# 64 columns of edge records are written by SyncE, one DMA each, instead of by GpSimd's indirect scatter

## What was changed

The columns 464 to 527 of the second scatter are no longer scattered by GpSimd ahead of layer 0 (its loop goes from 33 to 29 turns of 16 columns). ScalarE copies their records and rows to two buffers in SBUF, SyncE stores those to DRAM (`sync_rec`, `sync_row`), and in layers 0, 1 and the first four rounds of layer 2 SyncE copies each record from `sync_rec` to its row of `slots2` by a DMA of its own, 72 bytes from DRAM to DRAM, with both addresses from registers. It does so behind the store of a tile: 28 records for each of the 44 tiles of the loop in each of the six phases (7392), and the other 800 behind the tiles outside the loop. The row numbers come by a DMA of 28 to SBUF, two tiles ahead, and from there four at a time into registers.

```diff
@@ -51,6 +51,13 @@
 LATE = 256
 LATE_LAYER, LATE_ROUND, LATE_LAST = 44, 34, 32
 assert 2 * LATE_LAYER + 4 * LATE_ROUND + LATE_LAST == LATE
+
+
+SYNC = 64
+SYNC_FROM = COLS - LATE - SYNC
+SYNC_PHASES = 6
+SYNC_TILE = 28
+LOOPED = range(3, TILES - 3)
 STATE = 2 * D
 GATES = 3 * STATE
 LN_EPS = 1e-5
@@ -174,7 +183,8 @@
         FIVE = 5
         SC_RING, SC_HALF = 16, 8
         SC_TURNS = C // SC_RING
-        NOW_TURNS = (C - LATE) // SC_RING
+        NOW_TURNS = SYNC_FROM // SC_RING
+        assert SYNC_FROM % SC_RING == 0
         key_i = [sb("dst_i", [L, C], I32), sb("src_i", [L, C], I32)]
         type_i = sb("type_i", [L, C], I32)
         key = [sb("dst_f", [L, C]), sb("src_f", [L, C])]
@@ -267,8 +279,16 @@
                 .then_inc(rec_in, 16)
             sp.wait_ge(late_made, 4)
             sp.dma_start(T["late"], late_all[:].rearrange("p c w -> p (c w)")).then_inc(late_out, 16)
+            sp.wait_ge(sync_made, 4)
+            sp.dma_start(T["sync_rec"].rearrange("(p c) w -> p (c w)", p=L),
+                         sync_all[:].rearrange("p c w -> p (c w)")).then_inc(sync_out, 16)
+            sp.dma_start(T["sync_row"][:, 0:L * SYNC].rearrange("a (p c) -> (a p) c", p=L), sync_row[:])\
+                .then_inc(sync_out, 16)
+            sp.dma_start(T["sync_row"][:, L * SYNC:L * SYNC + 2 * SYNC_TILE], sync_row[0:1, 0:2 * SYNC_TILE])\
+                .then_inc(sync_out, 16)
             sp.wait_ge(rec_in, 32)
             sp.wait_ge(late_out, 16)
+            sp.wait_ge(sync_out, 48)
 
         @block.gpsimd
         def _(pool):
@@ -335,6 +355,11 @@
                 act.copy(late_all[:, :, 1], lane[1][:, late]).then_inc(late_made, 1)
                 act.copy(late_all[:, :, 2:REC2], attr[:, late, :]).then_inc(late_made, 1)
                 act.copy(K["late_row"][:], row[1][:, late]).then_inc(late_made, 1)
+                cols = slice(SYNC_FROM, SYNC_FROM + SYNC)
+                act.copy(sync_all[:, :, 0].bitcast(I32), key[0][:, cols]).then_inc(sync_made, 1)
+                act.copy(sync_all[:, :, 1], lane[1][:, cols]).then_inc(sync_made, 1)
+                act.copy(sync_all[:, :, 2:REC2], attr[:, cols, :]).then_inc(sync_made, 1)
+                act.copy(sync_row[:], row[1][:, cols]).then_inc(sync_made, 1)
 
             act.wait_ge(rest_in, 96)
             act.wait_ge(rows_done, 1)
@@ -607,6 +632,67 @@
         self.at += n
 
 
+class SyncScatter:
+
+
+    def __init__(self, K, T):
+        self.K, self.T, self.at = K, T, 0
+        self.outside = SLOT * SYNC - SYNC_PHASES * len(LOOPED) * SYNC_TILE
+
+    def begin(self, sp, make):
+
+        self.row_in = [make("sync_row_in0"), make("sync_row_in1")]
+        self.put = [make("sync_put0"), make("sync_put1")]
+        self.passed = make("sync_passed")
+        self.count, self.start = [], []
+        for place in range(TILES):
+            n = SYNC_TILE
+            if place not in LOOPED:
+                n = min(self.outside, self.outside % SYNC_TILE or SYNC_TILE)
+                self.outside -= n
+            self.count.append(n)
+            self.start.append(self.at)
+            self.at += n
+        assert self.at <= SLOT * SYNC and self.outside >= 0
+        self.loads, self.sent = [0, 0], [0, 0]
+        self.first = [min(p for p in range(q, TILES, 2) if self.count[p]) for q in range(2)]
+        for q in range(2):
+            self.load(sp, self.start[self.first[q]], q)
+            self.loads[q] += 1
+
+    def load(self, sp, at, q):
+        rows = slice(q * SYNC_TILE, (q + 1) * SYNC_TILE)
+        sp.dma_start(self.K["sync_idx"][:, rows], self.T["sync_row"][:, bass.ds(at, SYNC_TILE)])\
+            .then_inc(self.row_in[q], 16)
+
+    def tile(self, nc, sp, turn, b):
+
+        q, place = 1 - b, turn.place_in_round(b)
+        if turn.first is None:
+            n, at = SYNC_TILE, (place - LOOPED.start) * SYNC_TILE + self.start[LOOPED.start]
+            nth = turn.i + ((b - 3 - self.first[q]) // 2 + 1)
+        else:
+            n, at, nth = self.count[place], self.start[place], (place - self.first[q]) // 2 + 1
+        if n == 0:
+            return
+        sp.wait_ge(self.row_in[q], nth * 16)
+        sp.sem_inc(self.passed, 1)
+        for k in range(0, n, 4):
+            rows = numbers_of(nc, sp, SPE, self.K["sync_idx"], q * SYNC_TILE + k, 4, SLOT * PITCH - 1)
+            for m, row in enumerate(rows):
+                sp.dma_start(self.T["slots2"][bass.ds(row, 1), :], self.T["sync_rec"][bass.ds(at + (k + m), 1), :])\
+                    .then_inc(self.put[q], 16)
+        if turn.first is None or place + 2 < TILES and self.count[place + 2]:
+            self.load(sp, at + (SYNC_TILE * 2 if turn.first is None else n + self.count[place + 1]), q)
+
+    def end(self, sp):
+
+        for q in range(2):
+            sp.wait_ge(self.put[q], 16 * sum(self.count[q::2]))
+            last = max(p for p in range(q, TILES, 2) if self.count[p])
+            sp.wait_ge(self.row_in[q], 16 * ((max(last, LOOPED.stop + (LOOPED.stop + q) % 2) - self.first[q]) // 2 + 1))
+
+
 def sum_half(pe, K, S, prod, turn, h, width, by_row, scaled=None):
 
     pe.wait_ge(S.onehot, turn.half(h + 1))
@@ -759,8 +846,11 @@
                         sp.wait_ge(rel_ok, turn.place(b, 1) * 2 + 2)
                         sp.dma_start(table[:, bass.ds(tile, 1), :].rearrange("p t f -> p (t f)"), relrow[:])\
                             .then_inc(stored, 16)
+                    if turn.has(b):
+                        records.tile(nc, sp, turn, b)
             turns(sp, 0, body)
             sp.wait_ge(stored, 16 * TILES)
+            records.end(sp)
 
         @block.gpsimd
         def _(pool):
...
@@ -1146,9 +1239,12 @@
                             sp.wait_ge(row_ok, turn.place(b) + 1)
                             sp.dma_start(into[:, bass.ds(tile, 1), :].rearrange("p t w -> p (t w)"), row[:, odd, :])\
                                 .then_inc(stored[odd], 16)
+                            records.tile(nc, sp, turn, b)
                 weight(rnd + 1)
                 late.load(sp, LATE_ROUND)
+                records.begin(sp, lambda n, rnd=rnd: sem(f"{n}_{rnd}"))
                 turns(sp, rnd, body, rounds)
+                records.end(sp)
 
             def last_body(turn):
                 for b in range(2):
```

More of the change, by code:

```diff
@@ L128, in tables @@
         late=dram("late", (SLOT, LATE * REC2)),
+        sync_rec=dram("sync_rec", (SLOT * SYNC, REC2)),
+        sync_row=dram("sync_row", (1, SLOT * SYNC + 2 * SYNC_TILE), I32),
         xcol=dram("xcol", (NODES, D)),
@@ L204, in sort_edges @@
         late_all = sb("late_all", [L, LATE, REC2])
+        sync_all, sync_row = sb("sync_all", [L, SYNC, REC2]), sb("sync_row", [L, SYNC], I32)
         row_stage = sb("row_stage", [L, SC_RING], I32)
@@ L217, in sort_edges @@
         late_made, late_out, rec_in = sem("late_made"), sem("late_out"), sem("rec_in")
+        sync_made, sync_out = sem("sync_made"), sem("sync_out")
         passed, issued = sem("passed"), sem("issued")
@@ L701, in scaled, with layer0 @@
         return dve.tensor_scalar(out, y, self.mean_var[:, 0:1], self.rstd[:], ALU.subtract, ALU.mult)
-def layer0(nc, K, T, late, x, w_l, b_l, w_r, rel_weight):
+def layer0(nc, K, T, late, records, x, w_l, b_l, w_r, rel_weight):
     c, sb, sem, bank = phase(nc, "l0")
@@ L752, in _ @@
             late.load(sp, LATE_LAYER)
+            records.begin(sp, sem)
             table = T["rel"].rearrange("(p t r) f -> p t (r f)", p=LANES, r=RELS)
@@ L945, in add_biases, with layer1 @@
         dve.tensor_copy(self.K["b_n"][:, 1, :], self.b_raw[1][:, 4:6])
-def layer1(nc, K, T, late, bias, w_ih, w_hh, b_ih, b_hh, l0_w, l1_w):
+def layer1(nc, K, T, late, records, bias, w_ih, w_hh, b_ih, b_hh, l0_w, l1_w):
     c, sb, sem, bank = phase(nc, "l1")
@@ L1074, in _, with layer2 @@
             gated.add_biases(dve)
-def layer2(nc, K, T, late, w, l0_b, l1_b, e_w1, e_b1, rounds):
+def layer2(nc, K, T, late, records, w, l0_b, l1_b, e_w1, e_b1, rounds):
     c, sb, sem, bank = phase(nc, "l2")
@@ L1758, in gnn @@
                 ("slot_tile2", [1, TILES], I32), ("slot_col2", [1, TILES], I32),
-                ("late_rec", [128, max(LATE_LAYER, LATE_ROUND), REC2]), ("late_row", [128, LATE], I32))
+                ("late_rec", [128, max(LATE_LAYER, LATE_ROUND), REC2]), ("late_row", [128, LATE], I32),
+                ("sync_idx", [1, 2 * SYNC_TILE], I32))
         constants(nc, K)
@@ L1769, in gnn @@
         late = Late(K, T, *sems("late_loaded", 1), *sems("late_scattered", 1))
+        records = SyncScatter(K, T)
         with ExitStack() as g:
@@ L1775, in gnn @@
             scoped(("onehot", [128, ONEHOTS, HALF, LANES]), ("rows", [128, RING, STATE]))
-            layer0(nc, K, T, late, x, L0_gnn_W_l, L0_gnn_b_l, L0_gnn_W_r, L1_gnn_weight)
+            layer0(nc, K, T, late, records, x, L0_gnn_W_l, L0_gnn_b_l, L0_gnn_W_r, L1_gnn_weight)
             scoped(("w_ih_t", [128, 2, GATES]), ("w_hh_t", [128, 2, GATES]), ("w_comb", [128, 2, GATES]),
```

(4 more changed lines are left out.)

## The computation

```python
x = ln(x + l2norm(segment_mean(x[src], dst) @ W_l + b_l + x @ W_r))               # layer 0
x = ln(x + relu(segment_sum(hw[edge_type, src] * edge_weight, dst) + bias))       # layer 1
h = pad(x)                                                                        # layer 2, 5 rounds
for Wl in W:
    m = h @ Wl
    h = gru(segment_sum(m[src], dst), h)
x = ln(x + mlp(cat(h, x)))
e = silu(cat(x[src], x[dst], edge_attr_16) @ eW1 + eb1)                           # layer 3
m = silu(e @ eW2 + eb2)
x = ln(x + x + silu(cat(x, segment_sum(m, src)) @ nW1 + nb1) @ nW2 + nb2)
```

## Where the time went without the edit

| | |
|---|---|
| median of 3 | 10790.04 us |
| the profiled execution | 10784.81 us, span 10783.0 us |
| GpSimd (POOL) busy | 8049.7 us, 75% |
| TensorE (PE) busy | 6254.1 us, 58% |
| VectorE (DVE) busy | 5467.4 us, 51% |
| ScalarE (ACT) busy | 2184.2 us, 20% |
| mean share of the DMA engines in use | 26.0% by GpSimd's queue, 3.5% by SyncE's |

### Profiler output for the unedited kernel

How to read it: one execution, slowest core, us unless ns; L and a number is a source line. 1 busy time by engine, 2 the same in 40 slices (tenths; PEclk the granted TensorE clock), 3 DMA queues, 4 the chain that set the end, 5 groups by cost and what they waited for, 6 DMA issues and landing times. The chain is left out here.

```text
span 10783.0 us, 159259 instructions
## 1 busy us (share of the span) xinstructions
PE 6254.1 (58%) x41988; PEld 5705.6 (53%) x41989; DVE 5467.4 (51%) x13530; ACT 2184.2 (20%) x6278; POOL 8049.7 (75%) x8248
## 2 busy tenths in 40 slices
PE   0000000455534445777677767776777688879998
PEld 0000000334333334777677767776777678768887
DVE  8886000444434443555455545554555456656666
ACT  0000000111123321111111111111111123325665
POOL 3777777777777777777777777777777777777776
PEclk9999999766655556988888878898888899989999
DMA  2000000222322224333433343334333433342223
GB/s 65 2 2 2 11 16 7 78 77 77 74 74 59 59 58 82 108 108 109 95 108 108 109 94 109 109 109 94 109 108 109 94 108 109 109 90 62 62 63 54
DMA packets 443278, 830.37 MB, mean 77 GB/s; under 512 B 179829, under 2 KB 260694, under 8 KB 442430
## 3 DMA queue, kind: packets, MB, share of 16 engines
q0 software_dynamic: 329728, 718.19, 26.0%
q1 hardware_dynamic: 113339, 109.86, 3.5%
HBM read 739.73 MB, written 87.77 MB: 77 GB/s over the span
## 5 line engine op out<-in xcount | busy, mean ns | idle before, releaser
L579 POOL DMA_INDIRECT rows<-state_table,rec x4160 | 4063.3, 977 | 1275.5 <-issue 1237.2
L650 DVE TENSOR_TENSOR agg<-agg,l_prod 128x250 f32 (+2 forms) x5824 | 2218.1, 381 | 3284.8 <-PE l_prod L627 1673.7
L627 PE MATMUL l_prod<-onehot,rows 128*128 128x125 f32 x16640 | 2536.4, 315 | 1217.2 <-DMA rows<-state_table,rec 606.3
L627 PEld LDWEIGHTS l_prod<-onehot,rows 128*128 128x128 f32 x16640 | 2358.5, 226 | 1354.6 <-DVE agg L650 1055.2
L624 PE MATMUL l_prod<-rows,onehot 128*125 128x130 f32 (+1 forms) x3328 | 756.5, 401 | 2120.6 <-DMA rows<-in_x_dram,rec 1550.3
L624 PEld LDWEIGHTS l_prod<-rows,onehot 128*125 128x125 f32 x3328 | 660.2, 295 | 2195.4 <-issue 1823.6
L296 POOL DMA_INDIRECT slots_table<-rec_stage,row_stage x784 | 824.7, 1052 | 382.4 <-issue 241.3
L633 DVE TENSOR_TENSOR onehot<-iota_row,rec 128x500 f32<-128x500 f32 x1465 | 988.3, 675 | 41.6 <-PEq L107 40.9
L1572 POOL DMA_INDIRECT l_gathered<-xcol_table,l_slots x832 | 797.8, 959 | 265.8 <-issue 252.9
L579 POOL DMA_INDIRECT rows<-in_x_dram,rec x832 | 800.4, 962 | 253.8 <-issue 248.0
L579 POOL DMA_INDIRECT rows<-rel_table,rec x832 | 793.4, 954 | 261.8 <-issue 226.4
(11 more groups left out here) (268 smaller groups left out, 8900.7 us busy)
## 6 DMA issues: line engine op xcount, KB each, us to landing
rows<-state_table,rec POOLq DMA_INDIRECT x4160
rel_table<-l_relrow SPq DMA_DIRECT2D x50, 500.0 KB
state_table<-l_row SPq DMA_DIRECT2D x200, 125.0 KB
slots_table<-rec_stage,row_stage POOLq DMA_INDIRECT x1312
rows<-in_x_dram,rec POOLq DMA_INDIRECT x832
rows<-rel_table,rec POOLq DMA_INDIRECT x832
l_gathered<-xcol_table,l_slots POOLq DMA_INDIRECT x832
slots_table<-fill SPq DMA_DIRECT2D x8, 936.0 KB
```

What stands on the lines that cost most here:

```text
L579: pool.indirect_dma_start(out=K["rows"][:, r, 0:width], out_offset=None, in_=table, in_offset=bass.IndirectOffsetOnAxis(ap=K["rec"][:, c, ...
L627: last = pe.matmul(p[:, s * SLOT:s * SLOT + LANES], K["rows"][:, r, s * D:(s + 1) * D], oh, start=True, stop=True)
L650: dve.tensor_tensor(into, into, of, ALU.add).then_inc(S.added, 1)
```

## Timing with the edit

| | before | after |
|---|---|---|
| median of 8 | 10786.24 us | 15529.91 us (15506.04 to 15555.82) |
| ratio to before | | 1.44, 95% interval 1.4383 to 1.4417 |
| span of the profiled execution | 10783.0 us | 15550.2 us |
| GpSimd busy | 8049.7 us | 8008.7 us |
| TensorE busy | 6254.1 us | 6304.0 us |

A forecast was written before the change was run, and what follows sets the result against it. GpSimd was taken to bound the sort's second scatter and the six phases before the change, SyncE the phases after it. 10790 - 82 + 504 gave about 11210 us, range 10705 to 12000 us.

The forecast's parts named there:

- 64 fewer scatters take 82 us off at the front: Second scatter at the sort's end, bound by GpSimd: 64 fewer issues of 1.28 us save 82 us, all on the path.
- SyncE becomes the pacer: In six phases, SyncE's work for a tile takes 22.5 us against GpSimd's turn of 20.5 us, so SyncE sets the pace.
- its lag piles up and is paid at the round's end: SyncE's lag of about 46 tiles, 92 us less 8, is paid in each of six phases: some 504 us.
- a record costs 0.62 us on SyncE: SyncE, per record: 0.30 us of issue plus 0.18 and 0.14 of address work; 17.4 us for 28.
- The address work: SyncE, per record: two computed addresses, taken as 0.18 plus 0.14 us beside the issue.
- seven loads of four row numbers cost 0.5 us each: SyncE's turn: seven row-number loads at about 0.5 us, the lower end of single loads, add 3.5 us.
- The tile's own instructions and the load of the next indices: SyncE's turn: the tile's own load and store take 1.1 us, the load of the next indices 0.5 us.
- the excess of a turn is paid for about 46 tiles: Six phases: 2.0 us a tile over about 46 tiles, less 8 us hidden at each phase's end; some 504 us.
- The case named for a short record: SyncE: a record under 0.54 us fits the turn, time about 10710 us; chance of faster by over 0.2%: 0.33.
- The case named for a longer record: SyncE: a record at 0.75 us instead would give about 12,200 us; no chance of its own was given.
- the share of the DMA queues is no term: DMA queues: busy for under a third of the span, so their time adds nothing to the forecast.

## Review

### Why the prediction was wrong

The main cause of the measured outcome: SyncE needs 0.76 us to issue one DMA of 72 bytes from DRAM to DRAM, and 1.045 us from one such record to the next. 28 of them make SyncE's turn for a tile 37.6 us. GpSimd's turn, 16 gathers of 1.28 us, is 20.5 us, and in six phases nearly every tile waits for the difference. With 18 zeros from a fixed place in SBUF as the source of each DMA, and nothing else changed, an issue takes 0.228 us and the kernel 10726.86 us instead of 15529.91.

- That 64 fewer scatters take 82 us off at the front: right. Layer 0's first gather starts at 1821.76 us instead of 1907.63 us, 85.9 us earlier.
- That SyncE becomes the pacer: right. It went from waiting for all 200 rows of four rounds of layer 2 to waiting for 8. That its lag piles up and is paid at the round's end: right only in part. The first gather of a round, which waited for nothing before, waits 160.01 us for a store, but of the 4576.3 us that GpSimd stood idle before layer 2's gathers 574.5 ended with a last store and 2648.5 with TensorE, inside the rounds. With 17 us too many in each turn the row buffers stay full, and every engine before SyncE is held to its pace. With half as many records, where the turn was 1.1 us too long, the lag did arrive at the round's end, 50 to 55 us of it.
- That a record costs 0.62 us on SyncE, with 0.30 us for the issue: this is the step that failed. The 0.30 us was taken from stores of 125 partitions of SBUF to DRAM, and the record's DMA has DRAM on both sides. It cost 1.045 us from start to start, 0.76 us of it issue, of which 0.355 us go with DRAM as the source of a DMA to DRAM and 0.155 us with the nine parts that the record went in. The address work, 0.32 us predicted, was 0.28 us.
- That seven loads of four row numbers cost 0.5 us each: too low. The single loads from which that was taken had a median of 0.599 us, and these took 0.80 us, 0.84 with what goes around them. The tile's own instructions and the load of the next indices took 2.4 us, 1.6 predicted. So the turn is 28 x (1.045 - 0.62) + 7 x (0.84 - 0.5) + (2.4 - 1.6) = 15 us longer than the 22.5 us predicted.
- That the excess of a turn is paid for about 46 tiles in each of six phases, less the 8 us that each phase's end can hide: right in size. With the measured turn, and with the 82 us saved at the front, it gives (37.6 - 20.5) x 46 x 6 - 48 - 82 = +4590 us; measured are +4744 us. The 154 us between them are not taken apart; 8192 / 28 = 293 turns carry records, and not 276, which alone would give about +4880.
- The case named for a short record, under 0.54 us and about 10710 us, is what the source in SBUF gave: 0.41 us for a record, and 10726.86 us. The case named for a longer record, 0.75 us and 12,200 us, stood outside the range. A turn that is over its budget grows the time by 276 us for each microsecond, so the range had to be wider on the slow side than the doubt in one issue suggested.
- That the share of the DMA queues is no term: the runs bear it out. With all 8192 DMAs going out from SBUF the loss was gone, with half of the change only 307 us were lost, and in the changed kernel the packets of SyncE's queue took 2.9% of the DMA engines' time.

What an issue on SyncE is made of, from the changed kernel and five variants of it, one execution each, with the same number of records:

| source, words | parts | computed addresses | issue, median | kernel |
|---|---|---|---|---|
| DRAM, 18 (the change) | 9 | 2 | 0.762 us | 15529.91 us |
| DRAM, 18, fixed row | 9 | 1 | 0.737 us | 14669.12 us |
| DRAM, 17 (the last word left out) | 1 | 2 | 0.607 us | 14277.09 us |
| DRAM, 17, fixed row | 1 | 1 | 0.583 us | 13395.55 us |
| SBUF, 18 (zeros) | 1 | 1 | 0.228 us | 10726.86 us |
| SBUF, 17 (zeros) | 1 | 1 | 0.228 us | 10697.17 us |

The terms add up: 0.155 us for nine parts instead of one, 0.025 us for the second address, 0.355 us for DRAM as the source. The change's trace shows nine packets of 8 bytes for each record, 18 in SyncE's queue when the completions are counted, against 2 with 17 words. The Trainium skill, "DMA: Bandwidth & Descriptors", section "Why a DMA increments its semaphore by 16 and not by 1", says that software can split a contiguous run by its largest factor up to 16, so that it spreads over the DMA engines. For 18 words that is nine, and for 17 one. These traces agree with it for DRAM to DRAM, while the 18 words from SBUF went as one packet of 72 bytes.

Shown is that with the target in DRAM a source in DRAM makes the issue long. A source in DRAM does not do so by itself: SyncE's load of the next 28 row numbers, from a computed address in DRAM to SBUF, had an issue of 0.263 us (median) in the changed kernel. So DRAM on both sides is what the long issues have in common. What SyncE does in those 0.355 us is not shown. Nor was the kernel measured with the records' real contents in SBUF. The runs above stored zeros, and left out the load of the contents and the wait before a buffer is used again; a version that loads them needs two buffers more, and a later tile of 1024 bytes a partition then found 320 bytes left in SBUF. So the 68 and 98 us by which these two single executions were faster than the kernel before are what such a version starts from, not what it would bring.

### What to carry to other kernels

Before work is moved to an idle engine, compute that engine's turn against the turn of the engine that paces, and take the cost of each issue from a DMA of the same kind: the same memories at both ends, and the same number of parts. Below the pacer's turn the moved work cost the kernel nothing here, and each microsecond above it was paid once for every tile of every phase. Many small copies from DRAM to DRAM are the dear kind for the engine that issues them, even when the DMA queues are nearly idle.

### What the runs showed of the hardware

- The issue of a short plain DMA on SyncE had a median of 0.228 us from SBUF to DRAM, and of 0.583 us from DRAM to DRAM with the same 17 words, the same target and no computed source. From DRAM to SBUF, 112 bytes from a computed address, it was 0.263 us.
- The spread of a record over nine parts cost the issuing engine 0.155 us, and the kernel was 1253 us faster without it and without the last word.
- A load of four numbers into SyncE's registers had a median of 0.557 us beside short stores from SBUF, 0.80 us beside DRAM-to-DRAM copies, and 0.977 us with half as many copies for each tile; the shortest was 0.46 us in all. The Trainium skill, "DMA: Bandwidth & Descriptors", section "Latency and other measured facts", puts the floor of such a load at about 600 ns; the traces go below it, so here the measurement decides.
